# The node work of a graph network's layers: from a stage of its own into the edge rounds

**Trace summary.** The page is one execution under the profiler, slowest core; times in us unless marked ns, Lnnn a source line. Parts: engine busy times, 40 slices in busy tenths (PEclk is TensorE's granted clock), DMA queues, the critical chain, the costliest instruction groups (busy, mean ns, idle before and its releaser), DMA issues. The chain is left out here.

```text
span 4974.5 us, 93969 instructions
## 1 busy us (share of the span) xinstructions
PE 4350.2 (87%) x22191; PEld 3562.3 (72%) x22191; DVE 2701.0 (54%) x6817; ACT 1500.8 (30%) x2104; POOL 3361.2 (68%) x3531
## 2 busy tenths in 40 slices
PE   6898999888799999999989999999868888888875
PEld 5788888885688888888577777777645566666663
DVE  5664443435555555555734444444564477777777
ACT  3222222223222222222312222222145565655502
POOL 6777777773677777776477777777337777777710
PEclk7555555558655555555955555555785599999997
DMA  7777777773567766665355555555233476766662
GB/s 250 169 168 169 169 169 171 169 170 126 156 168 168 168 166 169 168 168 138 136 149 144 143 144 143 143 144 144 76 97 93 102 174 164 178 168 169 172 160 55
DMA packets 730613, 757.82 MB, mean 152 GB/s; under 512 B 121929, under 2 KB 631910, under 8 KB 730300
## 3 DMA queue, kind: packets, MB, share of 16 engines
q0 software_dynamic: 146432, 382.32, 28.5%
q1 hardware_dynamic: 474236, 321.50, 27.5%
q10 hardware_dynamic: 109888, 53.39, 3.8%
HBM read 587.96 MB, written 168.87 MB: 152 GB/s over the span
## 5 line engine op out<-in xcount | busy, mean ns | idle before, releaser
L673 POOL DMA_INDIRECT G<-B_table,idx x2496 | 2384.7, 955 | 772.4 <-issue 735.2
L948 PEld LDWEIGHTS PO<-hot,M 128*128 128x128 f32 x9984 | 2186.8, 331 | 225.5 <-ACT M L753 104.6
L948 PE MATMUL PO<-hot,M 128*128 128x42 f32 x9984 | 2236.2, 417 | 23.6 <-ACT M L753 8.9
L1430 DVE TENSOR_TENSOR M<-PX,G 128x1024 f32<-128x1024 f32 x624 | 763.5, 1224 | 1428.0 <-DMA G<-B_table,idx 1366.3
L753 ACT ACTIVATE M<-M 128x1024 f32<-128x1024 f32 x624 | 659.9, 1058 | 2509.4 <-DVE M L1430 2503.6
L676 POOL DMA_INDIRECT sorted_messages<-G,idx x832 | 799.8, 961 | 273.6 <-issue 211.7
L966 PE MATMUL PX<-A,hotT 126*128 126x256 bf16 x2496 | 636.9, 410 | 281.5 <-DVE M L1430 258.7
L966 PEld LDWEIGHTS PX<-A,hotT 126*128 126x128 bf16 x2496 | 280.0, 131 | 404.4 <-issue 302.4
L1172 PE MATMUL PT<-M,hT 128*128 128x128 f32 x2496 | 366.9, 293 | 106.4 <-DVE agg L1807 74.8
L1172 PEld LDWEIGHTS PT<-M,hT 128*128 128x128 f32 x2496 | 317.5, 200 | 154.3 <-issue 66.4
L1393 DVE TENSOR_SCALAR hotT<-rel,node_of 126x512 bf16<-126x512 bf16 x834 | 331.4, 397 | 9.2 <-PE PO L1153 6.5
(11 more groups left out here) (211 smaller groups left out, 3334.0 us busy)
## 6 DMA issues: line engine op xcount, KB each, us to landing
rel<-relative_targets SPq DMA_DIRECT2D x834, 126.0 KB
hT<-sorted_messages SPq DMA_DIRECT2D x312, 258.0 KB
sorted_messages<-inv ACTq DMA_DIRECT2D x404, 129.0 KB
G<-B_table,idx POOLq DMA_INDIRECT x2496
A<-A_table SPq DMA_DIRECT2D x624, 63.0 KB
A_table<-A3st SPq DMA_DIRECT2D x52, 384.0 KB, 2.7
B_table<-M SPq DMA_DIRECT2D x52, 256.0 KB, 2.3
sorted_messages<-G,idx POOLq DMA_INDIRECT x832
```

The source lines that it names most:

```text
L673: pool.indirect_dma_start(out=G[:, u, j * H:(j + 1) * H], out_offset=None, in_=B_d[l][:, :], in_offset=at).then_inc(s_G[u], 16)
L948: mm = pe.matmul(PO[:, s, h * WIN:(h + 1) * WIN], M[:, s, j * H + h * P:j * H + (h + 1) * P], hot[:, u4, j, :], start=(j == 0), stop=(j == ...
L1430: dve.tensor_tensor(out=M[:, u % 2, :], in0=PX[:, 0:2, :].rearrange("p b f -> p (b f)"), in1=G[:, u, :], op=ALU.add).then_inc(s_add, 1)
```

**Old kernel.**

| | before |
|---|---|
| median of 3 runs | 4973.32 us |
| the profiled execution | 4976.24 us |
| its span | 4974.5 us |
| TensorE matmuls busy | 4350.2 us (87%) |
| GpSimd busy | 3361.2 us (68%) |
| VectorE busy | 2701.0 us (54%) |
| ScalarE busy | 1500.8 us (30%) |
| mean granted TensorE clock | 0.632 of full speed |

**Task.**

```python
def conv(h, l):
    x_i = h[dst]
    x_j = h[src]
    m = mlp(jnp.concatenate([x_i, x_j - x_i], axis=1), phi_w1[l], phi_b1[l], phi_w2[l], phi_b2[l])
    agg = jax.ops.segment_sum(m, dst, num_segments=n) / deg
    return mlp(agg, psi_w1[l], psi_b1[l], psi_w2[l], psi_b2[l])
pr = x @ proj_w + proj_b
h = relu(conv(x, 0)) + pr
h = relu(conv(h, 1)) + h
return conv(h, 2)
```

**Change tried.** From round 5 of a layer on, each round also does the node work of one tile of 128 nodes, the tile whose number is the round's less five. Its steps lie behind the four groups of the round on each engine: the sums through `phi_w2` at the first, the hidden layer at the second, its output at the third, the new features and table products at the fourth, and the splitting of table A into three parts in the following round. Of the 49 tiles, 47 are done so and the last two behind the rounds. The check that decides between this path and the general one also asks whether the tile's edges are all summed by then. The clearing of the sums moves from GpSimd to ScalarE; the inverse counts are computed by tile on VectorE rather than through HBM; table rows are stored tile by tile.

```diff
+BEHIND = 5
+LOOPED = ROUNDS - BEHIND
...
+            def store_node_rows(l, t):
+
+                n = l * NB + t
+                sp.wait_ge(N.bev, n + 1)
+                sp.dma_start(B_d[l + 1][node_tile(t), :], B_n).then_inc(N.storeB, 16)
+                sp.wait_ge(N.lo, n + 1)
+                sp.dma_start(A3_d[l + 1][bass.ds(t * P * 3, P * 3), :].rearrange("(p c) f -> p (c f)", c=3),
+                             A3_n.rearrange("p c f -> p (c f)")).then_inc(N.storeA, 16)
...
+            def node_part(l, i, u):
+                t = i - BEHIND
+                if u == 0:
+                    if l < LAYERS - 1 and not (isinstance(t, int) and t < 1):
+                        second_rows(l, t - 1)
+                    zero_sums(l, t)
+                if u == 1:
+                    hidden_relu(l, t)
+                if u == 3 and l < LAYERS - 1:
+                    keep(l, t)
+                    first_rows(l, t)
...
+            def edge_sums(l, t):
+
+                n = l * NB + t
+                if not (isinstance(n, int) and n < 1):
+                    pe.wait_ge(N.h, n)
+                for h in range(2):
+                    mm = pe.matmul(z_p, w2[:, l, h, :], agg[:, h, node_tile(t)], start=h == 0, stop=h == 1)
+                mm.then_inc(N.z, 1)
+
+            def hidden_nodes(l, t):
+                pe.wait_ge(N.mean, l * NB + t + 1)
+                if l == 0:
+                    pe.matmul(pr_p, pw[:, :], hT[:, node_tile(t)], start=True, stop=True)
+                for h in range(2):
+                    mm = pe.matmul(u_p[:, h * P:(h + 1) * P], v1[:, l, h * P:(h + 1) * P], m_n, start=True, stop=True)
+                mm.then_inc(N.u, 1)
+
+            def update_nodes(l, t):
+                n = l * NB + t
+                pe.wait_ge(N.ur, 2 * n + 2)
+                for h in range(2):
+                    if l < LAYERS - 1:
+                        mm = pe.matmul(v_p, v2[:, l, h, :], u_n[:, h, :], start=h == 0, stop=h == 1)
+                    else:
+                        mm = pe.matmul(v_p, u_n[:, h, :], v2[:, l, h, :], start=h == 0, stop=h == 1)
+                mm.then_inc(N.v, 1)
+
+            def table_rows(l, t):
+                n = l * NB + t
+                pe.wait_ge(N.h, n + 1)
+                if not (isinstance(n, int) and n < 1):
+                    pe.wait_ge(N.bev, n)
+                    pe.wait_ge(N.lo, n)
+                pe.matmul(A_p, h_n, w1[:, l + 1, 0:H], start=True, stop=True)
+                pe.matmul(B_p, h_n, w1[:, l + 1, H:2 * H], start=True, stop=True).then_inc(N.tp, 1)
+
+            def node_part(l, i, u):
+                t = i - BEHIND
+                if u == 0:
+                    pe.wait_ge(s_acc, l * GROUPS + i * UNROLL - 1)
+                    edge_sums(l, t)
+                if u == 1:
+                    hidden_nodes(l, t)
+                if u == 2:
+                    update_nodes(l, t)
+                if u == 3 and l < LAYERS - 1:
+                    table_rows(l, t)
...
+            def edge_round(l, i, first=False, nodes=True):
                 for u in range(UNROLL):
                     edge_step(l, i, u, first=first and u == 0)
                     if l == 1:
                         (count_rest if u % 2 else count_before)(2 * i + u // 2, u // 2)
-
-            def edge_rounds(l, a, b):
+                    if nodes:
+                        node_part(l, i, u)
...
-                edge_sums(l, 0)
-                node_step(l, 0, first=True)
-                with pe.Fori(1, CHUNKS - 1, 1) as k:
-                    node_step(l, k)
-                node_step(l, CHUNKS - 1, last=True)
...
+            def node_part(l, i, u):
+                t = i - BEHIND
+                before = l < LAYERS - 1 and not (isinstance(t, int) and t < 1)
+                if u == 0:
+                    if before:
+                        table_parts(l, t - 1)
+                    if l == 0:
+                        dve.wait_ge(s_acc, i * UNROLL - 1)
+                        inverse_counts(t)
+                if u == 1:
+                    means(l, t)
+                if u == 2 and before:
+                    third_rows(l, t - 1)
+                if u == 3:
+                    new_rows(l, t)
...
                 dve.tensor_tensor(out=M[:, u % 2, :],
                                   in0=PX[:, 0:2, :].rearrange("p b f -> p (b f)"),
                                   in1=G[:, u, :], op=ALU.add).then_inc(s_add, 1)
+                if nodes:
+                    node_part(l, i, u)
                 build_hotT(l, i, u + 2)
                 build_hot(c + 2, g + 2, (u + 2) % UNROLL)
```

More of the change, by code:

```diff
@@ L317, in build, with slot_stored @@
         A_EVEN = 16 * len(range(0, CHUNKS, 2))
[L319 to L323, removed]
+        def slot_stored(eng, s_store, k, half):
+            if k > 1:
                 eng.wait_ge(s_store[half + 2 * (k % 2)], k // 2 * 16)
         def stored(eng, n):
[L328 to L334, removed]
+            if n == 0:
+                for half in range(2):
+                    for s_store in (s_storeB, s_storeA):
+                        eng.wait_ge(s_store[half], A_EVEN)
+                        eng.wait_ge(s_store[2 + half], CHUNKS * 16 - A_EVEN)
+            else:
+                eng.wait_ge(N.storeB, n * NB * 16)
+                eng.wait_ge(N.storeA, n * NB * 16)
         s_var = sem("variances_ready")
@@ L487, in _ @@
                 for k in range(6, CHUNKS):
-                    store_tables(0, k)
+                    store_tables(k)
+                sp.wait_ge(s_route0, 2)
+                for l in range(1, LAYERS):
+                    sp.dma_start(A3_d[l][NB * P * 3:NB * P * 3 + WIN3, :],
+                                 zero_rows[0:WIN3, 0:H // 2].bitcast(BF16)).then_inc(s_pad, 16)
                 sp.wait_ge(s_c, 5)
@@ L491, in _ @@
                     stored(sp, l)
[L492 to L498, removed]
+                    if l == 1:
+                        sp.wait_ge(s_pad, 16 * (LAYERS - 1))
+                    edge_loads(l, 0)
+                    with sp.Fori(1, BEHIND, 1) as i:
+                        edge_loads(l, i)
                     with sp.If(any_outside(sp)):
+                        with sp.Fori(BEHIND, ROUNDS, 1) as i:
+                            edge_loads(l, i)
                         sp.wait_ge(s_acc, (l + 1) * GROUPS)
@@ L503, in _ @@
                             sp.dma_start(far_i[:, 0:1], dst[:, bass.ds(t - 1, 1)]).then_inc(s_far_dst, 16)
[L504 to L515, removed]
+                        if l < LAYERS - 1:
+                            with sp.Fori(0, NB, 1) as t:
+                                store_node_rows(l, t)
+                        else:
+                            load_x_rows(0)
+                            with sp.Fori(1, NB, 1) as t:
+                                load_x_rows(t)
+                    with sp.Else():
+                        edge_loads(l, BEHIND)
+                        if l < LAYERS - 1:
+                            edge_loads(l, BEHIND + 1)
+                            with sp.Fori(BEHIND + 2, ROUNDS, 1) as i:
+                                edge_loads(l, i)
+                                store_node_rows(l, i - BEHIND - 2)
+                            for t in range(LOOPED - 2, NB):
+                                store_node_rows(l, t)
+                        else:
+                            load_x_rows(0)
+                            with sp.Fori(BEHIND + 1, ROUNDS, 1) as i:
+                                edge_loads(l, i)
+                                load_x_rows(i - BEHIND)
+                            for t in range(LOOPED, NB):
+                                load_x_rows(t)
                     if l == 1:
@@ L750, in edge_step, with node_rest, node_whole @@
+            def node_rest(l):
+                if l < LAYERS - 1:
+                    second_rows(l, LOOPED - 1)
+                for t in range(LOOPED, NB):
+                    node_whole(l, t)
+            def node_whole(l, t):
+                zero_sums(l, t)
+                hidden_relu(l, t)
+                if l < LAYERS - 1:
+                    keep(l, t)
+                    first_rows(l, t)
+                    second_rows(l, t)
             def edge_step(l, g, u):
@@ new lines, in edge_round, with edge_rounds, rest_of_layer @@
+                    if nodes:
+                        node_part(l, i, u)
+            def edge_rounds(l, a, b, nodes=True):
+                if nodes and a == BEHIND:
+                    edge_round(l, a)
+                    a = a + 1
+                with pe.Fori(a, b, 1) as i:
+                    edge_round(l, i, nodes=nodes)
+            def rest_of_layer(l, nodes):
+                if l == 0:
+                    edge_rounds(l, BEHIND, COUNTED + 1, nodes)
+                    pe.wait_ge(s_cnt, HEADS)
+                    pe.matmul(PT[:, 1, 0:HEADS], ones[:, :], many.rearrange("p a b -> p (a b)"),
```

(165 more changed lines are left out.)

565 lines of the change are left out of this document (226 added, 339 removed).

**Predicted.** Edge rounds were taken to run at the gathers' pace, 20.1 us a round, TensorE close behind. About 310 us saved and 320 us added nearly cancel near 4980 us; perhaps 50 us back from the clock gives 4930 us, range 4720 to 5060.

**After the run.** Change in run time: -2.3%.

| | before | after |
|---|---|---|
| median | 4972.17 us (4 runs) | 4856.84 us (4 runs, 4853.73 to 4862.24) |
| ratio, 95% interval | | 0.9766 [0.9749, 0.9783] |
| span of the profiled execution | 4974.5 us | 4855.1 us |
| mean granted TensorE clock | 0.632 | 0.64 |

A forecast was written before the change was run, and what follows sets the result against it.

The forecast's parts named there:

- 310 us for the stages: Between the layers' edge rounds: removing three stages frees 400 us, an estimated 30 us stays at each layer's end, about 310 saved.
- 320 us if the clock stays at half: Edge rounds: added TensorE products beyond spare time cost 2.9, 3.2 and 0.7 us a round by layer, times 47.
- less 50 us for the clock: Edge rounds: denser rounds see full TensorE clock part of the time, taking back perhaps 50 us.
- the products' term: Edge rounds: TensorE's added products cost 320 us at half clock, of which full clock takes back perhaps 50 us.
- 2 us of spare time a round for layer 2: Layer 2's edge rounds: TensorE assumed to have 2 us a round to spare against 2.7 us of new small products.
- the forecast that the clock decides: Edge rounds: saving and cost nearly cancel at half clock, near 4980 us; full clock part of the time takes back 50.
- full where matmuls are dense: Profile page before: TensorE's clock read as half in edge rounds and full where matmuls are dense.
- VectorE, ScalarE and the transfers have room: Edge rounds: these engines and transfers were taken to have room for the added tile work; no cost was added.
- The rival on the other side: Edge rounds: clock stays half and tile weight loads don't overlap, 0.65 us a small product, about 5090 us; slower overall 0.32.

**Why the prediction was wrong.**

The direction was right and the measured time lay in the range, but the gain was forecast at about 40 us and is 115 us by the medians. Point by point:

**The main cause of the outcome.** Between the rounds of the layers, in the gaps from the last gather of a layer to the next layer's first gather (in layer 2, to the filter's first scatter), the kernel lost 465.4 us before and 165.3 us after: 300 us saved. The rounds, the gathers' first to last, grew by 176 us (116.3, 57.4 and 2.6 us by layer). With 4.4 us elsewhere that makes the 119.4 us by which the profiled span fell. The forecast of 310 us for the stages came out, in part by luck: 400 us of gaps were forecast and 465 found, and 90 us that stay, where 165 stay.

**The step that failed: "320 us if the clock stays at half", less 50 us for the clock.** TensorE's cost in the rounds was taken as the price of the products beyond TensorE's idle time, 270 us after the clock's share. The rounds grew by 176 us, and most of that is not TensorE's time alone. With the stores of the table rows one round earlier (the early store), and every product kept, the rounds grew by only 49 us (to 1094.9, 1053.7 and 1041.9 us by layer) and the kernel took 4723.3 us. So the products' term was 221 us too high, and a wait that the prediction put at nothing, told further below, added 128 us; that the forecast still lay as near as it did is luck, as the two errors have opposite signs. Two things were mis-sized in the term:

- *The small products cost less than their price.* The prediction took 2 us of spare time a round for layer 2 (the trace has 1.4: 278.48 us busy of 300) and 2.7 us of new work, 0.45 us a product. The lines of 2900 to 3200 us of layer 2 after the change, TensorE's matmuls:

```profile
L1014 PE MATMUL PO<-hot,M 128*128 128x42 f32 x953 | 207.4, 410 | 0.0
L1032 PE MATMUL PX<-A,hotT 126*128 126x256 bf16 x240 | 63.6, 421 | 0.0
L1071 PE MATMUL PX<-node_w,v 128*128 128x128 f32 x60 | 18.3, 460 | 7.6 <-DVE node_w L1516 7.6
L1063 PE MATMUL PX<-agg,w 128*128 x60 | 18.0, 456 | 0.0
L1081 PE MATMUL PX<-v,node_w 128*128 128x128 f32 x59 | 17.7, 454 | 0.0
```

  The last three are the new products: 54.0 us in 15 rounds, 3.6 us a round, 0.60 us a product. Yet layer 2 grew by 2.6 us in all, not by 33. The same stretch, before and after in turn (length, busy time of PE, PEld, DVE, ACT, POOL, granted clock, DMA share, GB/s):

```profile
2900.00:3200.00 300.00, 278.48 (x1200) 234.91 (x1200) 124.97 (x270) 63.44 (x60) 226.94 (x240) 0.50 0.53 143
```

```profile
2900.00:3200.00 300.00, 292.42 (x1372) 276.77 (x1371) 151.80 (x388) 76.49 (x105) 227.12 (x240) 0.50 0.52 146
```

  TensorE's busy time rose by 13.9 us, 0.9 us a round, less than the 1.4 us that had been idle. The rest of the 54.0 us is mostly records that lie over one another: the five lines add up to 325.0 us within 292.4 us of busy time. The busy time of the weight loads rose by 41.9 us, 2.8 us a round, close to the 2.7 us forecast, but by that row 65 us of 300 had been free.

- *The clock in layers 0 and 1.* They ran at 0.50 before. With the change they run at 0.58 and 0.60, and with the early store at 0.64 and 0.66; layer 2, which has no table products, stays at 0.50. In 300 us of layer 1 TensorE was busy 276.6 us for 237 gathers before, and with the early store 276.2 us for 238 gathers and all the tiles' products: at the higher clock they cost no busy time. With only the table products made small (bf16), the granted clock was 0.52 and 0.50 and layer 1 still took 1109.7 us, where the change has 1112.3. With the early store added to that, TensorE was busy 300 of 300 us at half clock, and layer 1 took 1099.9 us where the early store with single-precision tables took 1053.7. So the forecast that the clock decides was right for layer 1, and by this comparison the clock is worth at least 46 us there alone, nearly the 50 us forecast for the kernel; for layer 0 no run shows its size. The Trainium skill says on its page "TensorE: Matmul & The Clock Gate" (Part 1) that the throttled state is the default and activity releases it. The trace agrees in that, in the round looked at, the clock rose while TensorE was recorded busy 3.00 us of 3 and was at 0.50 again behind two stretches with 2.06 and 0.93 us of work; that a recorded busy of 300 in 300 us stays at half clock is not what its table of states leads one to expect, and there the measurement decides.

The prediction read the page before as "full where matmuls are dense". The busy share of that page doesn't bear this out:

```profile
PE   6898999888799999999989999999868888888875
```

In the edge rounds the digits are 8 and 9 where the clock's are 5; in the last eight slices, in the filter, they are mostly 8 where the clock's are mostly 9.

**What the prediction left out: "VectorE, ScalarE and the transfers have room".** They had room in time, but their instructions stand in order. The part of a tile's table A rows that ScalarE writes first has one buffer, and the store that frees it stood behind the next round's loads in SyncE's stream. ScalarE waited 5.9 us a round for it (76.8 us in 13 rounds), with the next group's relu behind it. In the one round of layer 0 that was followed in the trace after (728 to 743 us), TensorE then had 2.06 and 0.93 us of work in two stretches of 3 us whose granted clock was 1.00 and 0.79, and the clock was at half again behind them. Of its idle time there 0.94 us ended with the held relu and 2.23 us with VectorE's means of the tile, so the store is not the only wait that stands there. That order of events is read from the trace; how the store's wait lowers the clock is argued and not shown. Shown by experiment is that the early store alone takes 128 us off the rounds' growth (176 to 49) while the clock of layer 0 rises from 0.58 to 0.64, and that most of the growth also goes with the store left late when TensorE's node work is made small (every product of the tiles one bf16 instruction: 1099.1 and 1054.8 us, the kernel 4709.1 us). With both, layers 0 and 1 took 1050.0 and 1051.1 us and the kernel 4652.8 us: no growth is left. The two causes alone leave 52 and 49 us of growth, together 176 us: they strengthen each other. In layer 1 the early store is worth 58.6 us with single-precision tables (1112.3 to 1053.7) and only 9.8 us with bf16 tables (1109.7 to 1099.9), so most of its worth there came with the higher clock; in layer 0 it is worth 67 and 86 us. The Trainium skill, on its page "TensorE: Matmul & The Clock Gate" (Part 1, architectural detail), calls ScalarE a strict first-in first-out engine; the trace agrees, since the relu whose input was ready at 733.40 us began at 734.74, behind the held copy.

**The rival on the other side.** If the clock stayed at half and a small product cost 0.65 us, about 5090 us was forecast; no row gives 0.65, and by the prediction's own sum it makes about 5160. The recorded price came near it in layer 2 (0.60 us at half clock), and the layer grew by 2.6 us.

**What stays open.** Why layer 0 is shorter with early store and bf16 tables (1068.8 us) than with the early store and single-precision tables (1094.9 us), while layer 1 is longer, wasn't settled; the waits of TensorE for VectorE's means, 21.5 us in 300 us of layer 0 with the early store and below 1 us with the bf16 tables added, point to the same drying-up at full clock, but no run isolates it. What raises the clock is open too: with early store and bf16 tables it was at 1.00 from 736 to 742 us in layer 0 (0.55 from 600 to 900 us), with no wide single-precision product in its rounds and TensorE recorded busy without a break from 700 to 740 us.

**What to carry to other kernels.**

When a stage is moved into a loop, count not only each engine's time but each buffer that exists once, and see where in the queue the transfer that frees it stands: a store behind the next round's loads held an engine with 33% load and, beside a TensorE with little room, cost 128 us. The recorded times of single instructions are not what they add to an engine: 54.0 us of them raised TensorE's busy time by 13.9 us in 300 and left the loop as long. And where the clock follows the work, the same wait can cost much or little: in layer 1 the late store cost 58.6 us where the clock rose to 0.66 without it, and 9.8 us where the clock was at half either way.

**What the runs showed of the hardware.**

Behind two products of 256 columns in single precision the granted clock of TensorE rose to full for a few microseconds, in 7 of the 13 rounds from 600 to 900 us (layer 0) and in 10 of the 14 from 1500 to 1800 us (layer 1). With these products in bf16 and the store early it stayed at 0.50 through 300 us of recorded full occupation in layer 1 (300.00 us busy of 300), but rose at times in layer 0 (0.55), so the wide products are not all that it answers to. That a lighter load of the same products could leave a layer no shorter (1109.7 us with bf16 tables, 1112.3 us with single-precision ones) was not expected.
